# Layer 0 attention: key sums by accumulating DMA and GpSimd with late closes, shift products first; layer 1 attention: first group's loads first

### What does this kernel compute?

```python
# layer 0 attention: S = 2048, 16 heads of 32, fp32, not causal
q = q * cos + rotate_half(q) * sin
k = k * cos + rotate_half(k) * sin
scores = jnp.einsum('bhqd,bhkd->bhqk', q, k) * scale
probs = jax.nn.softmax(scores, axis=-1)
ctx = jnp.einsum('bhqk,bhkd->bhqd', probs, v)

# layer 1 attention: 16 query heads, 4 key/value heads, causal, rotated q and k rounded to bf16
qk = jnp.einsum('bhtd,bhsd->bhts', xq, xk)
qk = jnp.where(causal[None, None], qk, -jnp.inf)
attn = jax.nn.softmax(qk, axis=-1) * N_EMBED ** (-0.5)
o = jnp.einsum('bhts,bhsd->bhtd', attn, xv)
```

### Which lines change?

In layer 0, of a unit's 16 tiles, four pairs (1,2), (5,6), (9,10), (12,13) are added by a DMA with accumulation, issued by GpSimd: the first tile of the pair is added into the buffer of the second. GpSimd adds the remaining 12 tiles (11 additions), the second tile of a pair five steps after its own step. TensorE sums none of a unit's tiles, except in the last unit: there five pairs go by DMA, GpSimd makes 6 additions, and TensorE sums four tiles. The product that closes a unit comes three steps later than before; ScalarE copies the values and the sums out at different times, and VectorE's reciprocal is cut in four pieces of 128 columns. In `scores` the two shift products come ahead of the key-by-query products.

In layer 1, k and q lie in memory by head, so that one head's rows are contiguous, and each of the stage's stores becomes two. The loads of group 0 are issued first, then the shift of unit 0, then the loads of group 1; the later groups' loads follow during the units. The operands' constant rows of group 1 are filled by GpSimd instead of VectorE.

```diff
-    def __init__(self, causal, groups, pool_steps, ahead, filled=0):
-        self.causal = causal
+    def __init__(self, causal, groups, pool_steps, ahead, filled=0, defer=0, pairs=None, on_pe=None):
+        self.causal, self.defer = causal, defer
         self.units = [(g, qc) for g in range(groups) for qc in (range(NQ) if g % 2 == 0 or not causal else range(NQ)[::-1])]
...
         self.by_pool, self.pool_count, adds = {}, {}, 0
+        self.pair, self.pair_count, self.pool_at = {}, {}, {}
         for u, (g, qc) in enumerate(self.units):
...
             columns.append(sum(QC - lo for _, _, lo in self.steps))
-            whole = [s for s in range(first + 1, last) if self.steps[s][2] == 0]
-            count = pool_steps[self.parts(u) - 1]
-            assert count <= len(whole)
-            mine = [whole[n * len(whole) // count] for n in range(count)]
+            if pairs is None:
+                whole = [s for s in range(first + 1, last) if self.steps[s][2] == 0]
+                count = pool_steps[self.parts(u) - 1]
+                assert count <= len(whole)
+                mine = [whole[n * len(whole) // count] for n in range(count)]
+                at = {s: s for s in mine}
+            else:
+                for a, b in pairs(u):
+                    self.pair[first + b] = first + a
+                    for s in (first + a, first + b):
+                        self.pair_count[s] = len(self.pair)
+                at = {s: s + (self.LAG + 3 if s in self.pair else 0) for s in range(first, last + 1)
+                      if s not in self.pair.values() and s - first not in on_pe(u)}
+                mine = sorted(at, key=lambda s: (at[s], s))
             self.by_pool[u] = mine
+            for s in mine:
+                self.pool_at.setdefault(min(at[s], last), []).append(s)
             for n, s in enumerate(mine):
                 self.pool_count[s] = adds + max(n, 1)
-            adds += max(count - 1, 0)
+            adds += max(len(mine) - 1, 0)
         self.tops = [(u, j, part, p) for u in range(len(self.units))
...
     def pe_sums(self, s):
-        return s not in self.by_pool[self.steps[s][0]]
+        return s not in self.by_pool[self.steps[s][0]] and s not in self.pair.values()
+    def pe_summed(self, u):
+        return [s for s in range(self.span[u][0], self.span[u][1] + 1) if self.pe_sums(s)]
+    def close_step(self, u):
+        return self.span[u][1] + (self.defer if u + 1 < len(self.units) else 0)
+    def closes(self, s):
+        return [u for u in range(len(self.units)) if self.by_pool[u] and self.close_step(u) == s]
...
-        return s + 1 + sum(bool(self.by_pool[u]) for u in range(self.steps[s][0]))
+        return s + 1 + sum(bool(self.by_pool[u]) and self.close_step(u) < s for u in range(len(self.units)))
     def closed(self, u):
-        return self.pe_count(self.span[u][1]) + bool(self.by_pool[u])
+        return self.pe_count(self.close_step(u)) + bool(self.by_pool[u])
...
-    plan = HeadPlan(False, HEADS // 4, (0, 0, 0, 12), 1, filled=16)
+    DEFER, LAST_UNIT = 3, HEADS // 4 * NQ - 1
+    PAIRS_ADDED, LAST_PAIRS_ADDED, LAST_SUMMED = ((1, 2), (5, 6), (9, 10), (12, 13)), ((1, 2), (3, 4), (5, 6), (7, 8), (9, 10)), (12, 13, 14, 15)
+    plan = HeadPlan(False, HEADS // 4, None, 1, filled=16, defer=DEFER,
+                    pairs=lambda u: PAIRS_ADDED if u < LAST_UNIT else LAST_PAIRS_ADDED,
+                    on_pe=lambda u: () if u < LAST_UNIT else LAST_SUMMED)
     LAG, NP, R = plan.LAG, 8, plan.RING
+    CHUNKS = 4
     GROUP = 4
...
         s_full, exp_done = ph.sem("s_full"), ph.sem("exp_done")
-        pv_done, pool_done = ph.sem("pv_done"), ph.sem("pool_done")
+        pv_done, pool_done, pair_done = ph.sem("pv_done"), ph.sem("pool_done"), [ph.sem(f"pair_done{b}") for b in range(2)]
         raw_ready, den_ready, rden_ready = ph.sem("raw_ready"), ph.sem("den_ready"), ph.sem("rden_ready")
...
+        def pair_added(eng, s):
+            n = plan.pair_count[s]
+            eng.wait_ge(pair_done[n % 2], 16 * ((n + 1) // 2))
         with nc.Block() as block:
...
                     pool.wait_ge(exp_done, 2 * s + 2)
+                    if s in plan.pair:
+                        pair_added(pool, s)
                     if m == 1:
...
                     pool.wait_ge(raw_ready, u + 1)
-                    pool.wait_ge(rden_ready, u + 1)
+                    pool.wait_ge(rden_ready, CHUNKS * (u + 1))
                     if u > 0:
...
+                def add_pair(s):
+                    pool.wait_ge(pv_done, plan.pe_count(s))
+                    pool.dma_start(prob[s % NP][:], prob[plan.pair[s] % NP][:], accum_op=ALU.add).then_inc(pair_done[plan.pair_count[s] % 2], 16)
                 for s in range(NS):
-                    u = plan.steps[s][0]
-                    if s in plan.by_pool[u]:
-                        add(s)
-                    if u > 0 and s == plan.span[u - 1][1] + LAG + 2:
-                        context(u - 1)
+                    if s - LAG in plan.pair:
+                        add_pair(s - LAG)
+                    for tile in plan.pool_at.get(s, []):
+                        add(tile)
+                    for u in range(NU - 1):
+                        if s == plan.close_step(u) + LAG + 3:
+                            context(u)
                 context(NU - 1)
...
                     bank_free("score", 2 * s + p)
-                    for o in range(2):
-                        for r, at in enumerate(HALVES):
-                            pe.matmul(to[:, r, :], k[g % 2][p][at, kt * P:(kt + 1) * P], q[u % 3][p][o][at, :], start=(o == 0), stop=False)
                     if p == 0 and s == plan.span[u][0]:
...
                     for r, at in enumerate(HALVES):
-                        mm = pe.matmul(to[:, r, :], ones2[at, :], shift[u % 2][p][at, :], start=False, stop=True)
+                        pe.matmul(to[:, r, :], ones2[at, :], shift[u % 2][p][at, :], start=True, stop=False)
+                    for o in range(2):
+                        for r, at in enumerate(HALVES):
+                            mm = pe.matmul(to[:, r, :], k[g % 2][p][at, kt * P:(kt + 1) * P], q[u % 3][p][o][at, :], start=False, stop=(o == 1))
                     mm.then_inc(s_full, 1)
...
                     u = plan.steps[s][0]
-                    first, last = plan.span[u]
                     if plan.pe_sums(s):
-                        if s == first and u > 0:
+                        if s == plan.pe_summed(u)[0] and u > 0:
                             pe.wait_ge(den_ready, u)
...
                             mm = pe.matmul(ps_d[h * D:(h + 1) * D, :], ones[:], prob[s % NP][:, h, :],
-                                           start=(s == first), stop=False, skip_group_check=True)
-                        mm.then_inc(pv_done, 1)
-                    if s == last:
-                        pe.wait_ge(pool_done, plan.pool_count[plan.by_pool[u][-1]])
-                        for h in range(GROUP):
-                            mm = pe.matmul(ps_d[h * D:(h + 1) * D, :], ones[:], acc[u % 2][:, h, :],
-                                           start=False, stop=True, skip_group_check=True)
+                                           start=(s == plan.pe_summed(u)[0]), stop=False, skip_group_check=True)
                         mm.then_inc(pv_done, 1)
+                    for u in plan.closes(s):
+                        close(u)
+                def close(u):
+                    if u > 0:
+                        pe.wait_ge(den_ready, u)
+                    pe.wait_ge(pool_done, plan.pool_count[plan.by_pool[u][-1]])
+                    for h in range(GROUP):
+                        mm = pe.matmul(ps_d[h * D:(h + 1) * D, :], ones[:], acc[u % 2][:, h, :],
+                                       start=not plan.pe_summed(u), stop=True, skip_group_check=True)
+                    mm.then_inc(pv_done, 1)
...
                             act.wait_ge(pool_done, plan.pool_count[s - NP])
+                        elif s - NP in plan.pair_count:
+                            pair_added(act, s - NP)
                     act.wait_ge(s_full, 2 * s + p + 1)
...
-                def take(u):
-                    act.wait_ge(pv_done, plan.closed(u))
+                def take_values(u):
+                    act.wait_ge(pv_done, plan.pe_count(plan.span[u][1]))
                     if u > 0:
                         act.wait_ge(ctx_ready, u)
-                        act.wait_ge(rden_ready, u)
                     act.activation(raw, ps_v[:], ACT.Copy).then_inc(raw_ready, 1)
+                def take_sums(u):
+                    act.wait_ge(pv_done, plan.closed(u))
+                    if u > 0:
+                        act.wait_ge(rden_ready, CHUNKS * u)
                     act.activation(den, ps_d[:], ACT.Copy).then_inc(den_ready, 1)
...
                     exponents(s, 0)
-                    exponents(s, 1)
                     for u in range(NU - 1):
```

(79 more changed lines are left out.)

### What does the profiler show before the change?

How to read it: one execution, slowest core, us unless ns; L and a number is a source line. 1 busy time by engine, 2 the same in 40 slices (tenths; PEclk the granted TensorE clock), 3 DMA queues, 4 the chain that set the end, 5 groups by cost and what they waited for, 6 DMA issues and landing times. The chain is left out here.

```text
span 3160.7 us, 44028 instructions
## 1 busy us (share of the span) xinstructions
PE 2588.4 (82%) x16195; PEld 1267.2 (40%) x16195; DVE 1921.6 (61%) x2879; ACT 1172.9 (37%) x1547; POOL 1671.9 (53%) x776
## 2 busy tenths in 40 slices
PE   8899999999999999463399999973544688888687
PEld 3444333334333343231277777752221222222233
DVE  5766666666666662375144444436885677876388
ACT  1114454455544456132033333321110355666311
POOL 1017777677776778377422222226764176367422
PEclk9999999999999999786699999995766899999899
DMA  6510001001001000220388888866651000000221
GB/s 216 173 40 18 18 18 57 18 21 44 18 18 31 18 8 5 76 79 28 96 256 255 257 254 255 258 203 224 194 157 41 14 8 8 12 8 8 74 73 66
DMA packets 159780, 286.44 MB, mean 91 GB/s; under 512 B 20976, under 2 KB 73968, under 8 KB 158480
## 3 DMA queue, kind: packets, MB, share of 16 engines
q1 hardware_dynamic: 133328, 210.81, 20.5%
q0 software_dynamic: 26304, 73.56, 7.8%
HBM read 209.98 MB, written 74.06 MB: 90 GB/s over the span
## 5 line engine op out<-in xcount | busy, mean ns | idle before, releaser
L621 DVE TENSOR_REDUCE at_top<-at_pair 128x2 f32<-128x1024 f32 x512 | 622.7, 1223 | 360.5 <-PE at_pair L469 360.3
L333 POOL TENSOR_TENSOR at_acc<-at_acc,at_prob 128x2048 f32<-128x2048 f32 x160 | 731.9, 4574 | 22.6 <-ACT at_prob L567 1.9
L567 ACT ACTIVATE at_prob<-at_pair 128x1024 f32<-128x1024 f32 x512 | 523.3, 1025 | 581.5 <-PE at_pair L491 577.8
L944 DVE TENSOR_REDUCE at_top<-at_pair 128x2 f32<-128x1024 f32 (+3 forms) x320 | 329.8, 1060 | 137.3 <-PE at_pair L834 81.8
L469 PE MATMUL at_pair<-at_k,at_q 64*128 64x512 f32 x2048 | 396.1, 468 | 10.4 <-issue 9.6
L487 PE MATMUL at_pair<-at_q,at_k 64*128 64x512 f32 x2048 | 359.3, 430 | 31.6 <-DVE at_top L621 13.6
L920 ACT ACTIVATE at_prob<-at_pair 128x1024 f32<-128x1024 f32 (+3 forms) x320 | 280.9, 896 | 248.2 <-PE at_pair L821 142.8
L1397 POOL DMA_INDIRECT ex_xe<-mid_x,ex_at x128 | 147.9, 1155 | 391.6 <-DVE ex_at L1507 366.4
L1428 PE MATMUL ex_ps_g<-ex_xeT,ex_gu 128*128 128x256 f32 x1536 | 342.7, 380 | 0.0
L1428 PEld LDWEIGHTS ex_ps_g<-ex_xeT,ex_gu 128*128 128x128 f32 x1536 | 288.2, 191 | 35.8
L487 PEld LDWEIGHTS at_pair<-at_q,at_k 64*128 64x128 f32 x2048 | 166.4, 185 | 321.4 <-issue 227.8
(11 more groups left out here) (233 smaller groups left out, 3434.6 us busy)
## 6 DMA issues: line engine op xcount, KB each, us to landing
ex_gu<-in_gate_up SPq DMA_DIRECT2D x64, 768.0 KB, 5.2
mid_expert_out<-ex_y SPq DMA_DIRECT2D x64, 512.0 KB, 3.4
mid_qk<-at_k SPq DMA_DIRECT2D x64, 256.0 KB
ex_dn<-in_down SPq DMA_DIRECT2D x64, 256.0 KB, 5.3
at_k<-mid_qk SPq DMA_DIRECT2D x8, 1024.0 KB, 8.9
at_q<-mid_qk SPq DMA_DIRECT2D x32, 256.0 KB, 3.1
at_q<-mid_qk SPq DMA_DIRECT2D x128, 64.0 KB, 3.1
mid_ctx<-at_ctx SPq DMA_DIRECT2D x32, 256.0 KB, 2.4
```

Of the source, the lines that this page charges most:

```text
L333: pool.tensor_tensor(acc[u % 2][:], acc[u % 2][:], prob[s % NP][:], ALU.add).then_inc(pool_done, 1)
L567: act.activation(prob[s % NP][:, 2 * p:2 * p + 2, :], bank("score", 2 * s + p)[:], ACT.Exp, scale=D ** -0.5).then_inc(exp_done, 1)
L621: dve.reduce_max(top[u % 2][:, 2 * p:2 * p + 2, j, part], bank("top", n)[:], AX).then_inc(top_done, 1)
L944: dve.reduce_max(top[u % 2][:, 2 * p:2 * p + 2, j, part], bank("top", n)[:, :, 0:plan.keys(n)], AX).then_inc(top_done, 1)
```

### How fast was the old version?

| | before |
|---|---|
| time, median of 3 (lowest to highest) | 3156.17 us (3154.97 to 3160.13) |
| profiled execution | 3162.81 us, span 3160.7 us |
| mean granted TensorE clock | 0.915 |
| PE, PEld busy | 2588.4 us (82%), 1267.2 us (40%) |
| DVE, ACT, POOL busy | 1921.6 us (61%), 1172.9 us (37%), 1671.9 us (53%) |
| DMA | 286.44 MB, mean 91 GB/s |

### Did it help?

Change in run time: -3.9%.

| | before | after |
|---|---|---|
| time, median (lowest to highest) | 3156.75 us (3154.97 to 3160.13) | 3035.25 us (3032.45 to 3037.78) |
| profiled execution, span | 3162.81 us, 3160.7 us | 3032.45 us, 3030.7 us |
| PE busy | 2588.4 us | 2497.9 us |
| POOL busy | 1671.9 us | 1714.2 us |

The ratio is 0.9614, with a 95% interval of 0.9597 to 0.963: 121.5 us faster, against 94 us forecast.

The account below looks back on a forecast made before the run. The prediction took TensorE as the limit in layer 0 attention, busy 64.73 of 67 us per unit. It summed -64 - 9 - 5 + 16 - 32 = -94 us, so about 3062 us, between 3020 and 3112.

Parts of the forecast that it names:

- The order of the shift products: Layer 0 scores: putting the two shift products ahead of the key-by-query products was counted as zero.
- The sums' products at 1.07 us each, 64 us: Layer 0 attention: fifteen units lose all four TensorE products summing tiles over the keys, 60 steps, 64 us less.
- The transfers, charged with 16 us: Layer 0: accumulating transfers land in 8 to 10 us, just meeting the exponents; 1 us charged per unit, 16 us.
- The slower rival: Layer 0: transfers land in 15.8 us, exponents wait some 10 us in fifteen units, about 3212 us; chance of slower 0.07.
- The last close, 9 us back: Layer 0's last unit: its close waited 14.1 us for GpSimd; with six additions instead of eleven, 9 us back.
- Late closes and the reciprocal in pieces, 5 us: Layer 0 units: closing later and cutting the reciprocal in pieces remove about 5 us of short stalls.
- Layer 1, 32 us: Layer 1 attention's start: TensorE begins 8 us earlier, the 24.8 us shift-transfer wait goes nearly whole; 32 us less.
- its first 8 us: Layer 1's start: VectorE filled the second group's operands before TensorE began at 2419.8; now 8 us earlier.
- The smaller stores, charged with 1 us: Stores of the stage feeding layer 1, each split in two: may cost 1 us.

### Why was the prediction right in direction and range, and where its sum missed?

The kernel went from 3156.75 to 3035.25 us, inside the range of 3020 to 3112 us. The likeliest time, 3062 us, was 27 us too slow: 94 us of gain forecast, 121.5 us measured. The main cause of the gain is what layer 0 attention, which TensorE limits, no longer makes TensorE do or wait for. The sums over the keys moved from TensorE to transfers and GpSimd: with them put back, and the closes at their old place, the kernel took 34 us more (47 us over fifteen units of the trace). The two shift products of a score moved ahead of its key-by-query products: with the old order put back it took 21 us more, and the new order alone took 32 us off the kernel before. The start of layer 1 attention gave 33 us, and the reciprocal in pieces 12 us. Each of these is uncertain by some 7 us.

The range held partly by luck. The sums were priced too high, by 14 us, and the transfers that replace them too high as well, by about 13 us over fifteen units: the two errors cancel, 48 us forecast for both together and 47 us measured. What is left of the miss is mainly the order of the shift products, which the sum put at nothing. The reciprocal in pieces gave some 7 us more than forecast, and the last unit 6 us less.

Step by step:

- **The order of the shift products was counted as zero, with no reason given. This step failed, and it is the main reason for the miss.** With the old order put back the changed kernel took 21 us more; with the new order alone the old kernel took 32 us less (3127.01 against 3159.91 us on the same chip). The gain is 0.10 to 0.11 us each time the scores follow a product over 128 rows (with v, or the sums): 1.16 instead of 1.26 us for that half step. With the shift products first only behind the product with v, fifteen units took 914.7 us, no more than with the shift first everywhere (917.1 us).

  The traces also show the place of the 0.10 us. The four f32 score products start in two pairs. Directly behind the product with v the second pair starts 0.34 us after the first, and behind query-by-key products 0.23 us (medians over layer 0). Behind the shift products it is 0.42 us in both orders, and in both orders one group of f32 products stands there in this half step. So the new order does away with the one place that took 0.34 us.

  Why that place is slow is argued, not shown: the first weight load behind the product with v starts only together with its own product in both orders, and it takes 183 ns for the f32 scores and 93 ns for the bf16 shift products, so the shorter load there would save about 0.09 us.

  The Trainium skill, "TensorE: Matmul & The Clock Gate", section "The mechanism", says that a weight load overlaps running matmuls only when its row group differs. At this place the trace agrees, since the product with v spans all 128 rows and the load behind it is not ahead of its product. Within the product with v it does not: its eight weight loads, all over 128 rows, are done in 0.16 us while its eight products run for 1.07 us. The measurement decides, so the rule alone does not explain the 0.10 us.

- **The sums' products at 1.07 us each, 64 us. The mechanism held, the size failed.** Busy time was taken for cost. With the sums back on TensorE (and the units' closes at their old place) the changed kernel took 34 us more. In the trace a step with sums takes 4.48 us and one without 3.64 us, so 60 steps are worth 50 us: 1.08 us is saved in one half step and 0.24 us comes back in the next as a wait for ScalarE to empty a PSUM pair (0.40 us before a weight load). Of these 50 us the transfers and the last unit take some back, as the next two steps say.

- **The transfers, charged with 16 us for exponents that wait for their buffers. Such waits came, but small.** They land in 7.5 us, below the 8 to 10 us estimated, and it is GpSimd's additions that wait for them, 77.0 us in all. The waits that can cost time, ScalarE's for buffers held by transfers or by GpSimd and the closes', are in these rows of the changed kernel:

```profile
PE at_ps_d L569 <- POOL at_acc L369: 13.5, 5, 7.1
...
ACT at_prob L615 <- POOL at_acc L369: 7.9, 8, 2.3
ACT at_prob L615 <- DMA at_prob<-at_prob: 7.1, 3, 2.8
```

  15.0 us of ScalarE's waits stand against 6.1 us for GpSimd's additions with the sums on TensorE. The fifteen units kept 47 of the 50 us, so the transfers and the late closes together cost about 3 us there. The slower rival, in which the transfers would land in 15.8 us and hold up every unit, did not happen.

- **The last close, 9 us back. Its wait shrank nearly as forecast, but most of the gain went elsewhere.** The last unit's close waited 14.1 us for GpSimd before and waits 7.1 us now, 7 us less. What the step left out is that the unit before now closes three steps into the last unit, and there TensorE waits 4.8 us for GpSimd, which is still adding the earlier unit's tiles. From the last transpose of query maxima on TensorE to the copying out of the last sums it was 78.1 us before and is 75.1 us now, 3 us less. With the sums of the first fifteen units on TensorE and no late close, the same last unit took 68.2 us, 10 us less than before, and its close waited 5.9 us.

- **Late closes and the reciprocal in pieces, 5 us. Direction right, too small.** With the reciprocal in one piece the kernel took 12 us more. One piece of 3.34 us keeps VectorE from the maxima, and TensorE waited 13.6 us for them over the layer before, 14.9 us with one piece, and 0.4 us in the changed kernel. What the late closes gave was not run by itself.

- **Layer 1, 32 us. The size held; for its first 8 us the forecast named one of two limits.** With the layer 0 part alone the kernel took 33 us more. TensorE began 9.4 us after the block's start instead of 18.0 us, and the first scores came 30.6 instead of 63.6 us after it. The prediction put the first 8 us down to VectorE filling a second group's operands. But TensorE's wait before the change ended with the first group's own loads (28.6 us for at_q<-mid_q), at 2419.8 us. VectorE was filling the second group until 2420.3 us and took its first maxima directly behind:

```profile
2419.37 0.91 DVE L714 MEMSET at_q<- 32x1024 uint32 x1 [0.27 <-DVE at_q L714]
2420.39 1.96 DVE L944 TENSOR_REDUCE at_top<-at_pair 128x2 f32<-128x256 f32 x4
```

  The two ended within 0.5 us of each other. By these rows neither removed alone would have brought the maxima much forward; that was not run. In the changed kernel the wait ends with the fill of the first group:

```profile
PE at_pair L895 <- DVE at_q L773: 21.1, 1, 21.1
```

  The queue of SyncE's transfers in a window over these loads, first before (2402 to 2449 us), then after (2305 to 2311 us; packets, MB, share of the 16 engines):

```profile
q1 hardware_dynamic: 611, 2.36, 12.5%
```

```profile
q1 hardware_dynamic: 288, 0.79, 43.9%
```

  12.5% of 16 engines is as much as two engines, for 47 us on end, at 51 GB/s; in the trace two packets were on their way for 95% of that time. By head and with contiguous rows the first group's 0.79 MB moved at 131 GB/s over its window. The Trainium skill, "DMA: Bandwidth & Descriptors", section "Why a DMA increments its semaphore by 16 and not by 1", says that the number of engines is the largest up to 16 that divides both sides' slowest dimension; the old load's slowest dimension was the 2 of its source, and the trace agrees with its 12.5%. The smaller stores, charged with 1 us, cost nothing that the traces show: the stages from layer 0 attention to layer 1 attention took 1108.3 us, and 1108.9 us before. How much of the 33 us is the layout and how much the order of the loads was not run apart.

The sum by measured sizes, over fifteen units of the traces: 31.3 us for the order in the old kernel, 11.6 us more with the reciprocal in pieces and ScalarE's two copies at different times, and 47.1 us for the sums (with the transfers and late closes that go with them), is 90.0 us. Layer 1 adds 33.6 us, and the remaining stretches 6.4 us, to the 130 us between the two profiled spans.

### What carries over to other kernels?

Price work taken off the limiting engine by the period of the loop with and without it, not by its busy time: a row of 1.07 us was worth 0.84 us here, since the next wait moved up behind it. Look at what stands directly behind a product that fills all rows of the array: a short bf16 product there, instead of an f32 one, was worth 0.1 us each time, 21 to 32 us in all. Ask what an engine that was not the limit must still finish when the last unit begins: TensorE waited 4.8 us there for additions of the unit before. Read the DMA share of a stretch of slow loads: a flat 12.5% was as much as two engines of sixteen, and it went away when the source was laid out with contiguous rows (the order of the loads changed at the same time).

### What was not expected of the hardware?

- Two bf16 products of 64x512 ahead of four f32 ones shortened a half step by 0.10 us, with the same products in it (1.26 to 1.16 us).
- An accumulating transfer of 1 MB from one buffer in SBUF to another landed in 7.5 us, sooner than the plain 1 MB loads from memory (8.3 us), though it also reads what it adds to. Its issue kept GpSimd 0.9 us.
- With 65 such transfers, at a DMA share of 0.41, GpSimd's additions took 4653 ns on average instead of 4574, and TensorE's products with v stayed at 604 ns (605 before).
